# A two-layer cross-attention kernel: score weights read contiguously, VectorE's small jobs one to a slot, turned scores first in each slot

## The chip, the cores and the metric

The kernel runs on one NeuronCore of one Trainium2 chip. The metric is the device time of one execution in microseconds; of several executions the median is taken. Engines are called TensorE (PE in the rows; PEld is its weight load), VectorE (DVE), ScalarE (ACT), GpSimd (POOL) and SyncE (SP, which here issues nearly all DMAs).

## What is computed

Eight batches of a 512 x 512 input x pass through two gated layers of cross-attention to a context of 512 keys, each followed by a small network. Cut to what matters:

```python
def xattn(memory, query, heads, bias):            # per batch: query [512, 512], memory [512, 1024]
    k, v = split(memory); Q = query * dh ** -0.5  # dh = 512 / heads
    w = softmax(Q @ k.T + bias)                   # per head, over 512 keys
    return w @ v
x = x + tanh(g_xattn[0]) * xattn(ctx, layernorm(x), heads=16, bias=b + length mask)       # layer 0
x = x + tanh(g_ffn[0])   * tanh(layernorm(x) @ W0 @ W1 @ W2 + bias0)                     # "f"
x = x + tanh(g_xattn[1]) * xattn(ctx, layernorm(x), heads=8, bias=key mask)               # layer 1
x = x + tanh(g_ffn[1])   * quantised_ffn(layernorm(x))                                   # the second part of the program
```

## The kernel before

The program has two parts. `phase1` does everything up to the input y of the last network, `phase2` that network. The change lies in `phase1` and in the class `Plan` that orders it.

**Phases and slots.** A phase is one layer's attention for one batch: 16 phases, in the order (0,0), (0,1), (1,0), then (0,b), (1,b-1) for b = 2 to 7, then (1,7). A phase with layer 0 has 16 heads, one with layer 1 has 8. A phase has four groups g of four slots j; `BASE` gives each phase's first slot. `GAPS` puts 12 empty slots ahead of phase 2 and ahead of the last phase, since their queries come out of the phase just finished. Every engine runs through the slots in order and does, in each, what the plan lists for it. All five programs are written out ahead, and nothing is reordered at run time; engines wait for each other by semaphores.

**What a slot holds for TensorE** (`pe_steps`). (a) Score products "S" of block j of 128 queries against the 512 keys, one per head (four heads in layer 0; two in layer 1, each of two products), into a ring of three PSUM banks. Their only use is the row maximum, which VectorE takes (L580, `nmax`). The 128 queries are every fourth one: the weights are `qs[..., j:S:T]`. (b) Six slots later (`LAG_B`) the turned scores "ST", keys by queries, two products for each pair of heads in layer 0 and four in layer 1, into a ring of two pairs of banks; they hold the negative maximum as extra rows of qs. ScalarE takes the exponential of them (L500, `p`). (c) One slot later the product with the values "PV" (L405). (d) Odd products in the same ring of pairs (`x_job`): "qT" turns a normalised query tile, "fT" and "f" do the folded network of layer 0, "fold" multiplies its three weight matrices once. (e) At the end of a group "sums" (L452, column sums of the exponentials) and "back" (L461, turning the output), in the ring of three banks. Before the change S and ST alternate: S0, ST0, S1, ST1, S2, S3, PV, odd products, sums, back.

**VectorE** takes in each slot the maxima, at a group's end the split of the maxima into two parts and their transposition into `mx_rows` (L588 to L595), then for sums the inverse (L603, L605) and for back the scaled output (L615), and then the odd jobs the plan gives it: "stats" of a tile (L632, L634), "x_ffn" (L641, adding f), "y_max" (L647). `claim_dve` allows six odd jobs in a slot without scores or with layer 1's, and two in one with layer 0's. **GpSimd** adds pairs of exponentials (L702), does "rstd" (L712 to L717), the low parts of q and k (L727, L722) and "x_add" (L735). **ScalarE** also normalises (L541), copies a turned query twice into `cq` (L517, L518), and takes the value product (L508).

**The way of a query.** stats, rstd, norm, qT, the copies into the one buffer `cq`, q_low, then SyncE stores it (`q_store`) to DRAM, and `q_rows` reads it back for each group, split in high and low parts, into qs. Keys go the same way through `ck` (`k_load`, `k_store`, `k_rows`). `max_rows` writes mx_rows into rows 96 and 97 of qs by four DMAs (L844), at the end of the slot after the group's last; the group's first turned scores are two slots later. `weights` loads three matrices of 1 MB each in slot 0. The helpers `heads_of`, `stacks` and `norm_no` only look up which heads, parts of qs and tile a job takes.

## Time and profile before

| | |
|---|---|
| median of 3 runs | 2382.07 us (2375.41 to 2382.34) |
| the profiled execution | 2371.68 us, its span 2369.9 us, mean granted TensorE clock 0.938 |
| busy | TensorE 2060.0 us (87%), VectorE 1474.5 (62%), ScalarE 1172.5 (49%), GpSimd 986.6 (42%) |
| the part this document is about | 0 to 1413 us |
| the second part of the program | 1413 us to the end |
| DMA | 398.73 MB, mean 168 GB/s |

Times in the rows are microseconds from the start of the span unless marked ns. "Busy" of TensorE counts a product from its start to its modelled end, and products overlap: the distance between two starts is the better measure of what one costs. A bracket at the end of a row tells how long the engine was idle before it and what ended that.

### The profile page before, as it was taken

What the parts mean: (1) busy time and instruction counts of PE and PEld (TensorE: products, weight loads), DVE (VectorE), ACT (ScalarE), POOL (GpSimd) and SP (SyncE); (2) the same over time, 40 slices, a digit from 0 to 9 for tenths busy, and PEclk for the clock granted to TensorE, in tenths of its full rate; (3) what the DMA queues carried; (4) which work ended last, traced back from release to release, by engine and by line L of the source; (5) the groups of instructions that cost most, each with busy time, mean ns of one, the idle gap of its engine ahead of it and who ended that gap; (6) DMA issues with size and microseconds to landing.
All of it is one profiled execution on the core that took longest, in us unless ns stands there. A gap on an engine that the chain in (4) does not pass through costs nothing. (4 is left out here: it accounts for less than half of the span.)

```text
span 2369.9 us, 27630 instructions
## 1 busy us (share of the span) xinstructions
PE 2060.0 (87%) x9407; PEld 1376.3 (58%) x9407; DVE 1474.5 (62%) x2216; ACT 1172.5 (49%) x1307; POOL 986.6 (42%) x1002
## 2 busy tenths in 40 slices
PE   2799798998989989989999758999999898059999
PEld 1554354554545545545545427888888687048887
DVE  3476357557566576575764448677656689965554
ACT  2365345545446446454454222222257766965554
POOL 3365545747657558476555342111123366000000
PEclk9999799999989989999999878999999999579999
DMA  7861476665675586666630425556468847945542
GB/s 192 218 174 32 115 186 154 151 178 134 147 172 152 138 180 149 168 146 156 162 107 29 136 101 183 196 204 231 160 225 307 296 155 259 335 143 165 166 151 79
DMA packets 240304, 398.73 MB, mean 168 GB/s; under 512 B 20586, under 2 KB 110330, under 8 KB 239388
## 3 DMA queue, kind: packets, MB, share of 16 engines
q1 hardware_dynamic: 239588, 395.92, 57.8%
q8 instruction: 75, 1.23, 0.2%
q10 hardware_dynamic: 576, 1.05, 0.1%
q14 instruction: 65, 0.53, 0.1%
HBM read 242.92 MB, written 153.21 MB: 167 GB/s over the span
## 5 line engine op out<-in xcount | busy, mean ns | idle before, releaser
L580 DVE TENSOR_REDUCE nmax<-psum 128x1 f32<-128x512 f32 x768 | 501.8, 685 | 336.7 <-PE psum L373 333.0
L702 POOL TENSOR_TENSOR acc<-p 128x1024 f32<-128x1024 f32 x192 | 458.5, 2392 | 344.1 <-PE psum L452 217.3
L500 ACT ACTIVATE p<-psum,key_bias 128x1024 f32<-128x1024 f32 x384 | 415.9, 1111 | 332.9 <-PE psum L389 313.5
L373 PE MATMUL psum<-kT,qs 102*128 102x512 f32 (+1 forms) x1024 | 427.3, 485 | 68.7 <-DVE nmax L580 48.6
L373 PEld LDWEIGHTS psum<-kT,qs 102*128 102x128 f32 (+1 forms) x1024 | 292.1, 313 | 224.2 <-DVE nmax L580 179.4
L389 PE MATMUL psum<-qs,kT 98*128 98x512 f32 (+1 forms) x1024 | 319.6, 415 | 27.1 <-DMA qs<-mx_rows 11.2
L405 PE MATMUL psum<-p,v 128*32 128x512 f32 (+1 forms) x1536 | 291.9, 644 | 2.0 <-ACT p L500 1.9
L1303 PE MATMUL psum<-x_hl,gate_hl 128*128 128x512 f32 x1152 | 273.2, 396 | 4.9 <-issue 4.9
L1350 PE MATMUL psum<-w_hl,o_hl 128*128 128x512 f32 x1152 | 263.4, 391 | 4.8 <-issue 4.8
L1303 PE MATMUL psum<-x_hl,w_hl 128*128 128x512 f32 x1152 | 265.0, 392 | 1.8 <-ACT ev L1375 1.8
L1350 PEld LDWEIGHTS psum<-w_hl,o_hl 128*128 128x128 f32 x1152 | 217.7, 189 | 50.2 <-issue 4.9
L1303 PEld LDWEIGHTS psum<-x_hl,gate_hl 128*128 128x128 f32 x1152 | 216.8, 190 | 49.3 <-issue 5.3
L1303 PEld LDWEIGHTS psum<-x_hl,w_hl 128*128 128x128 f32 x1152 | 217.0, 189 | 48.4 <-ACT ev L1375 3.0
L389 PEld LDWEIGHTS psum<-qs,kT 98*128 98x128 f32 (+1 forms) x1024 | 199.2, 200 | 77.4 <-DMA qs<-mx_rows 17.6
L1375 ACT ACTIVATE ev<-psum 128x1024 f32<-128x1024 f32 x96 | 97.9, 1021 | 268.7 <-PE psum L1303 268.7
L1656 POOL TENSOR_SCALAR sig<-work 128x1024 uint16<-128x1024 f32 x96 | 129.3, 1356 | 185.4 <-ACT work L1395 166.0
L541 ACT ACTIVATE xn<-x,rstd 128x512 f32<-128x512 f32 x128 | 103.2, 811 | 133.7 <-POOL rstd L717 122.7
L1616 DVE TENSOR_TENSOR o_hl<-uq,o_hl 128x1024 fp32r<-128x1024 int16 x48 | 58.8, 1225 | 127.8 <-ACT o_hl L1457 127.8
L603 DVE STREAM_TRANSPOSE totals<-psum 128x512 f32<-128x512 f32 (+1 forms) x64 | 37.3, 583 | 158.3 <-PE psum L452 158.1
L432 PE MATMUL psum<-w_ffn,xnT 128*128 128x512 f32 x256 | 119.8, 611 | 0.0
L1395 ACT ACTIVATE work<-gate_q,numbers 128x1024 f32<-128x1024 int16 x96 | 106.7, 1143 | 13.9 <-POOL sig L1656 13.9
L1496 DVE TENSOR_REDUCE cols<-ev 128x1 f32<-128x1024 f32 x48 | 58.4, 1217 | 86.5 <-ACT ev L1375 86.5
(130 smaller groups left out, 2344.3 us busy)
## 6 DMA issues: line engine op xcount, KB each, us to landing
qs<-q_parts SPq DMA_DIRECT2D x192, 256.0 KB
raw_up<-up SPq DMA_DIRECT2D x90, 512.0 KB, 4.5
q_parts<-cq SPq DMA_DIRECT2D x122, 256.0 KB, 3.1
kT<-k_parts SPq DMA_DIRECT2D x96, 256.0 KB
gate<-ev SPq DMA_DIRECT2D x48, 512.0 KB, 3.6
work<-gate SPq DMA_DIRECT2D x48, 512.0 KB, 6.0
up<-ev SPq DMA_DIRECT2D x48, 512.0 KB, 3.0
x<-in_x SPq DMA_DIRECT2D x64, 256.0 KB, 3.9
```

The lines of the kernel that those rows point to most:

```text
L373: done = nc.tensor.matmul(d_bank(n), qs[0:K, g, k, j:S:T], kT[0:K, b % 2, 4 * g + k, :], start=(i == 0), stop=last)
L389: done = nc.tensor.matmul(pair(n)[:, i, :], kT[0:K, b % 2, 4 * g + k, P * kc:P * kc + P], qs[0:K, g, k, :], start=(m == 0), stop=last)
L405: done = nc.tensor.matmul(o_bank[w * h:w * h + w, :], v[:, b % 2, kc, P * g + w * h:P * g + w * h + w], p[:, n % P_RING, h, :], start=(kc ...
L432: done = nc.tensor.matmul(x_bank, xnT[:, c, :], w_ffn[:, c, :], start=False, stop=(c == C - 1))
L500: nc.scalar.activation(p[:, m % P_RING, 2 * pr:2 * pr + 2, :], pair(n), ACT.Exp, bias=key_bias[:, layer, b, kc:kc + 1]).then_inc(a_free, 1)
L541: nc.scalar.activation(xn_tile(n), x_tile(x_key(kind, ph, t)), ACT.Identity, bias=rstd[:, n % 4, 2:3], scale=rstd[:, n % 4, 1:2]).then_inc ...
L580: nc.vector.tensor_reduce(nmax[:, group(ph, g) % 2, col:col + 1], d_bank(n), AX.X, ALU.max).then_inc(d_free, 1)
L702: nc.gpsimd.tensor_tensor(acc[:, k, hs, :], p[:, m % P_RING, hs, :], p[:, (m + 1) % P_RING, hs, :], ALU.add).then_inc(acc_step, 1)
L1303: last = nc.tensor.matmul(place[:, half, :], weights[:, 2 * s + half, a, c, :], x_hl[:, par, b, c, :], start=(t == 0), stop=(t == len(term ...
L1350: last = nc.tensor.matmul(psum[:, 4 * (b % 2) + j, :], o_hl[:, z % 2, a, 512 * i + P * j:512 * i + P * j + P], down_hl[:, 2 * s + i, b_, : ...
L1395: nc.scalar.activation(sigmoid_place(q), gate_q[:, m, :], ACT.Sigmoid, scale=sc["gate_scale"][:, 0:1]).then_inc(sigmoid_done, 1)
L1656: nc.gpsimd.tensor_scalar(sig[:, q % SIGS, :], sigmoid_place(q), SIG, 1.0, ALU.mult, ALU.mult).then_inc(sig_done, 1)
```

## The change

1. `scores` takes block j as the contiguous columns `P * j:P * j + P` of qs. The layout of the maxima follows: VectorE's transposition writes `mx_rows` straight, and the DMAs of `max_to_rows` write pieces of 32 elements. In layer 1 `stacks` pairs the parts of qs as [0, 1] and [3, 2], so that the two last parts lie next to each other.
2. In a slot TensorE does ST0, S0, ST1, S1, S2, S3 (layer 1: ST, S0, S1), then PV and the rest.
3. `dve_room` allows VectorE, in slots of layer 0's scores from phase 3 on, one odd job in the first three slots of a group and none in the last (two in layer 1's and in the first phases). "back" goes a slot behind "sums"; x_add and the chains behind it go a slot later; y_max goes a slot later.
4. Query chains: turned queries stay three slots apart from phase 3 on; in phases 2 and 15 the steps of the chain follow in the same slot and `ck` serves as a second buffer beside `cq` (with the waits that this needs, one of them on SyncE ahead of the key load of batch 2). The queries of batch 1 come five slots later, those of later batches three slots earlier.
5. `GAPS` is 7, 7 instead of 12, 12. The weights are loaded in two steps, two matrices in slot 1 and one in slot 5; the fold starts in slot 6 instead of 4.

The diff; left out are the two places where the semaphore of the weights becomes one for each step:

```diff
@@ -52,8 +52,8 @@
         self.act, self.dve, self.pool, self.sp = (sem("held_" + e) for e in ("act", "dve", "pool", "sp"))
 
 
-GAPS = 12, 12
-FIRST_SLOT, PREP_SLOT, FOLD_SLOT, FOLD_END = -30, -8, 4, 15
+GAPS = 7, 7
+FIRST_SLOT, PREP_SLOT, FOLD_SLOT, FOLD_END = -30, -8, 6, 15
 LAG_B = 6
 SLOTS_A = 4 * G
 ROWS_QK, ROWS_MAX, ROWS_BIAS = 96, 98, 102
@@ -92,13 +92,14 @@
                 self.put(self.sp_end, s + 4 * g + 4, "max_rows", ph, g)
                 end = s + 4 * g + LAG_B + 5
                 self.put(self.d, end, "sums", ph, g)
-                self.put(self.d, end, "back", ph, g)
+                self.put(self.d, end + 1, "back", ph, g)
                 for k in (0, 1):
                     at = s + 4 * g + LAG_B + 2 * k + 2
                     for half in range(heads_of(ph) // 2):
                         self.put(self.pool, at + half, "add", ph, g, k, half)
         self.chains(0)
-        self.put(self.sp, FOLD_SLOT - 4, "weights")
+        self.put(self.sp, FOLD_SLOT - 5, "weights", 0)
+        self.put(self.sp, FOLD_SLOT - 1, "weights", 1)
         self.chains(1)
         at = FOLD_SLOT - 1
         for stage in (0, 1):
@@ -119,8 +120,16 @@
                     return slot
             slot += 1
 
+    def dve_room(self, slot):
+
+        if slot not in self.a:
+            return 6
+        if self.a[slot][0] < 3 or PHASES[self.a[slot][0]][0]:
+            return 2
+        return self.a[slot][2] < T - 1
+
     def claim_dve(self, slot, *what):
-        while len(self.dve.get(slot, [])) >= (6 if slot not in self.a or PHASES[self.a[slot][0]][0] else 2):
+        while len(self.dve.get(slot, [])) >= self.dve_room(slot):
             slot += 1
         self.put(self.dve, slot, *what)
         return slot
@@ -128,16 +137,18 @@
     def query(self, slot, ph, t, kind):
 
         at = self.claim_dve(slot, "stats", kind, ph, t)
-        self.put(self.pool, at + 1, "rstd", kind, ph, t)
-        self.put(self.act, at + 1, "norm", kind, ph, t)
-        at += 2
-        while any(self.x.get((s, k), "-")[0] == "qT" for s in (at - 1, at, at + 1) for k in (0, 1)) or (
+        later = ph not in (2, NP - 1)
+        self.put(self.pool, at + later, "rstd", kind, ph, t)
+        self.put(self.act, at + later, "norm", kind, ph, t)
+        at += later + 1
+        near = later * (1 if ph < 3 else 2)
+        while any(self.x.get((s, k), "-")[0] == "qT" for s in range(at - near, at + near + 1) for k in (0, 1)) or (
                 (at, 0) in self.x and (at, 1) in self.x):
             at += 1
         self.claim_x(at, ("qT", ph, t), (1, 0))
-        self.put(self.pool, at + 1, "q_low", ph, t)
-        self.put(self.sp, at + 2, "q_store", ph, t)
-        return at + 2
+        self.put(self.pool, at + later, "q_low", ph, t)
+        self.put(self.sp, at + later + 1, "q_store", ph, t)
+        return at + later + 1
 
     def chains(self, ph):
         layer, b = PHASES[ph]
@@ -152,7 +163,7 @@
                 self.put(self.sp, at + 3 if b else s - (14, 4, 3, -1)[g], "k_store", b, g)
                 self.put(self.sp, s + 4 * g - 6, "k_rows", b, g)
                 self.put(self.sp, s + 4 * g - 4, "v_load", b, g)
-            at = BASE[PHASE_OF[0, b - 1]] + 12 if b > 2 else 8 if b == 2 else s - 20 if b else s - 17
+            at = BASE[PHASE_OF[0, b - 1]] + 9 if b > 2 else 8 if b == 2 else s - 15 if b else s - 17
             for t in range(T):
                 step = 3 if b > 1 else 2 if b else 1
                 self.put(self.sp, at + step * t - 3 if b else FIRST_SLOT, "x_load", "q0", b, t)
@@ -162,19 +173,20 @@
             self.put(self.sp, s + 4 * g - 5, "q_rows", ph, g)
             if not layer:
                 self.put(self.sp, s + 4 * g - 5, "k_bias", b, g)
-        end = s + 4 * (G - 1) + LAG_B + 6 + 4 * (ph == 1)
+        end = s + 4 * (G - 1) + LAG_B + 7 + 4 * (ph == 1)
         for t in range(T):
             self.put(self.sp, end - 4 + t, "x_load", "l1" if layer else "l0", b, t)
             self.put(self.pool, end + t // 2, "x_add", ph, t)
         f_end = 0
         for t in range(T):
-            at = self.claim_dve(end + 1 + t // 2, "stats", "y" if layer else "f", ph, t)
-            self.put(self.pool, at + 1, "rstd", "y" if layer else "f", ph, t)
-            at += 1
+            later = ph not in (0, NP - 3, NP - 1)
+            at = self.claim_dve(end + later + t // 2, "stats", "y" if layer else "f", ph, t)
+            at += later
+            self.put(self.pool, at, "rstd", "y" if layer else "f", ph, t)
             self.put(self.act, at, "norm", "y" if layer else "f", ph, t)
             if layer:
                 self.put(self.sp, at + 1, "y_store", b, t)
-                self.claim_dve(at, "y_max", ph, t)
+                self.claim_dve(at + 1, "y_max", ph, t)
                 continue
             at = self.claim_x(max(at + 1, f_end), ("fT", ph, t), (0,))
             at = self.claim_x(at + 1, ("f", ph, t), (1, 0))
@@ -218,7 +230,7 @@
         a, b, v = self.a.get(s), self.b.get(s), self.v.get(s)
         score = [("S", *a, h) for h in range(heads_of(a[0]))] if a else []
         turned = [("ST", *b, k) for k in range(heads_of(b[0]) // 2)] if b else []
-        out = score[0:1] + turned[0:1] + score[1:2] + turned[1:2] + score[2:]
+        out = turned[0:1] + score[0:1] + turned[1:2] + score[1:]
         if v:
             out.append(("PV", *v))
         for k in (1, 0):
...
@@ -330,8 +342,12 @@
 
         return (p[:, 0, 0:2, :], p[:, 0, 2:4, :], p[:, 1, 0:2, :])[g - 1] if b == 0 and g else ck[:, :, :]
 
+    def q_place(ph, t):
+
+        return t if ph == 0 else 4 * (ph in (2, NP - 1) and t % 2)
+
     def q_both(ph, t):
-        return (p[:, 1, 2:4, :], p[:, 2, 0:2, :], p[:, 2, 2:4, :])[t - 1] if ph == 0 and t else cq[:, :, :]
+        return (cq[:, :, :], p[:, 1, 2:4, :], p[:, 2, 0:2, :], p[:, 2, 2:4, :], ck[:, :, :])[q_place(ph, t)]
 
     def q_stored(eng, ph, t):
 
@@ -339,10 +355,12 @@
 
     def q_place_free(eng, ph, t):
 
-        n = plan.Q["qT", ph, t]
-        if n >= T:
-            was = next(w for w, m in plan.Q.items() if m == (n - 1 if n > T else 0))
-            q_stored(eng, *was[1:])
+        n, k = plan.Q["qT", ph, t], q_place(ph, t)
+        before = [w for w, m in plan.Q.items() if m < n and q_place(*w[1:]) == k]
+        if before:
+            q_stored(eng, *before[-1][1:])
+        if k == 4:
+            eng.wait_ge(k_out[G - 1], 32 * (PHASES[ph - 1][1] + 1) if ph == 2 else 32 * B)
 
     def filled(eng, what):
 
@@ -354,7 +372,7 @@
 
     def stacks(ph, g, h):
 
-        return [2 * h, 2 * h + 1] if PHASES[ph][0] else [h]
+        return [3 * h, h + 1] if PHASES[ph][0] else [h]
 
     def pe_program(pe):
         def scores(ph, g, j, h):
@@ -370,7 +388,7 @@
             for i, k in enumerate(parts):
                 last = i == len(parts) - 1
                 K = ROWS_BIAS if last else ROWS_QK
-                done = nc.tensor.matmul(d_bank(n), qs[0:K, g, k, j:S:T], kT[0:K, b % 2, 4 * g + k, :],
+                done = nc.tensor.matmul(d_bank(n), qs[0:K, g, k, P * j:P * j + P], kT[0:K, b % 2, 4 * g + k, :],
                                         start=(i == 0), stop=last)
             done.then_inc(d_full, 1)
 
...
@@ -592,7 +610,7 @@
             if k:
                 was = divmod(k - 1, G)
                 dve.wait_ge(m_in[was[1]], max_rows(was[0]))
-            nc.vector.transpose(mx_rows[:, :].rearrange("p (a j) -> p j a", j=T), mx[:, :, :].bitcast(F32)).then_inc(m_step, 1)
+            nc.vector.transpose(mx_rows[:, :], mx[:, :, :].rearrange("p j c -> p (j c)").bitcast(F32)).then_inc(m_step, 1)
 
         def inverse(ph, g):
             n, k, hs = plan.D["sums", ph, g], group(ph, g), heads_of(ph)
@@ -775,6 +793,9 @@
             sp.dma_start(x[:, k, :], source).then_inc(x_in[k], 16)
 
         def k_load(b, g):
+            if b == 2 and g == 0:
+                for t in (1, 3):
+                    q_stored(sp, 2, t)
             if b == 1 and g == 0:
                 sp.wait_ge(k_out[0], 32)
             else:
@@ -840,9 +861,9 @@
         def max_to_rows(ph, g):
             hs, layer = heads_of(ph), PHASES[ph][0]
             sp.wait_ge(m_step, 3 * group(ph, g) + 3)
+            to = qs[ROWS_QK:ROWS_MAX, g, layer:4 - layer, :].bitcast(F32).rearrange("p h (j i a) -> p i h j a", j=T, i=4)
             for i in range(4):
-                sp.dma_start(qs[ROWS_QK:ROWS_MAX, g, layer::1 + layer, P * i:P * i + P].bitcast(F32),
-                             mx_rows[32 * i:32 * i + 2 * hs, :]).then_inc(m_in[g], 16)
+                sp.dma_start(to[:, i], mx_rows[32 * i:32 * i + 2 * hs, :].rearrange("c (j a) -> c j a", j=T)).then_inc(m_in[g], 16)
 
         def x_ffn_store(b, t):
             key = "x_load", "l0", b, t
@@ -872,16 +893,16 @@
             sp.dma_start(c_len.bitcast(I32), dram["itok_Bx1_68_817"].rearrange("b o -> (b o)").partition_broadcast(P)).then_inc(consts_in, 16)
             sp.dma_start(c_b1, dram["L1_xattn_b"].partition_broadcast(P)).then_inc(consts_in, 16)
 
-        def weights():
-            for out, name in ((w1t, "w1t"), (w2, "L0_ffn_aux_weight2"), (w0t, "w0t")):
-                sp.dma_start(out, dram[name].rearrange("(c p) d -> p c d", p=P)).then_inc(weights_in, 16)
+        def weights(stage):
+            for out, name in ((w0t, "w0t"),) if stage else ((w1t, "w1t"), (w2, "L0_ffn_aux_weight2")):
+                sp.dma_start(out, dram[name].rearrange("(c p) d -> p c d", p=P)).then_inc(weights_in[stage], 16)
 
         for s in plan.slots:
             for what in plan.sp.get(s, []):
                 if what[0] == "x_load":
                     x_load(*what[1:])
                 elif what[0] == "weights":
-                    weights()
+                    weights(*what[1:])
                 elif what[0] == "k_bias":
                     k_bias(*what[1:])
                 elif what[0] == "k_load":
```

## Rows read from the trace of the kernel before

**Rows 1.** stretches: length, busy us of PE, PEld, DVE, ACT, POOL; clock, DMA share, GB/s

```profile
373.30:693.40 320.10, 297.59 (x1392) 165.00 (x1388) 199.76 (x369) 165.75 (x201) 200.82 (x216) 0.95 0.62 155
...
373.30:1313.20 939.90, 874.31 (x4092) 483.16 (x4085) 575.37 (x1062) 482.51 (x578) 586.83 (x623) 0.95 0.59 144
1313.20:1360.50 47.30, 31.21 (x112) 20.53 (x112) 26.68 (x46) 12.11 (x14) 15.44 (x23) 0.78 0.50 140
...
0.00:97.00 97.00, 34.94 (x112) 24.43 (x112) 34.17 (x64) 25.46 (x42) 27.66 (x53) 1.00 0.85 218
...
266.40:373.30 106.90, 99.89 (x388) 58.21 (x392) 63.04 (x111) 40.58 (x52) 43.08 (x52) 0.90 0.76 179
```

**Rows 2.** weight loads of score (L373) and turned products (L389), 400 to 1300 us

```profile
L373 PEld LDWEIGHTS psum<-kT,qs x717: 307/309/337, 401.8 to 1283.1; 102*128 102x128 f32 x180
...
L389 PEld LDWEIGHTS psum<-qs,kT x728: 186/190/338, 403.6 to 1299.2; 96*128 96x128 f32 x93, 98*128 98x128 f32 x89
```

**Rows 3.** timeline of TensorE, 16 heads: start, duration, line, operation

```profile
703.20 0.73 PE L389 MATMUL psum<-qs,kT 98*128 98x512 f32 x2 [1.17 <-DMA qs<-mx_rows]
703.77 0.39 PE L373 MATMUL psum<-kT,qs 102*128 102x512 f32 x1
...
726.71 0.62 PE L373 MATMUL psum<-kT,qs 102*128 102x512 f32 x1
...
727.88 0.64 PE L389 MATMUL psum<-qs,kT 98*128 98x512 f32 x2
728.35 0.64 PE L373 MATMUL psum<-kT,qs 102*128 102x512 f32 x2
728.92 1.07 PE L405 MATMUL psum<-p,v 128*32 128x512 f32 x8
729.91 0.62 PE L373 MATMUL psum<-kT,qs 102*128 102x512 f32 x1
```

**Rows 4.** the same, 8 heads

```profile
615.68 0.86 PE L373 MATMUL psum<-kT,qs 96*128 96x512 f32 x2
...
618.90 0.86 PE L373 MATMUL psum<-kT,qs 96*128 96x512 f32 x2
```

**Rows 5.** timeline of VectorE, and TensorE's stalls behind it

```profile
660.74 0.82 PE L373 MATMUL psum<-kT,qs 102*128 102x512 f32 x1 [2.28 <-DVE nmax L580]
...
708.85 0.69 DVE L647 TENSOR_REDUCE yall<-xn 128x1 f32<-128x512 f32 x1 [2.53 <-ACT xn L541]
...
711.64 0.81 PE L373 MATMUL psum<-kT,qs 102*128 102x512 f32 x1 [2.16 <-DVE nmax L580]
...
727.61 2.47 DVE L580 TENSOR_REDUCE nmax<-psum 128x1 f32<-128x512 f32 x4
```

**Rows 6.** timeline of TensorE at the sums of groups, and of GpSimd

```profile
655.05 1.07 PE L452 MATMUL psum<-acc,ones 128*32 128x256 f32 x16
...
693.35 1.05 PE L452 MATMUL psum<-acc,ones 128*32 128x256 f32 x16
...
714.10 2.26 PE L452 MATMUL psum<-acc,ones 128*32 128x512 f32 x16
...
733.70 1.49 PE L452 MATMUL psum<-acc,ones 128*32 128x512 f32 x12
...
694.50 2.39 POOL L702 TENSOR_TENSOR acc<-p 128x1024 f32<-128x1024 f32 x1 [6.50 <-PE psum L452]
...
709.38 2.35 POOL L702 TENSOR_TENSOR acc<-p 128x1024 f32<-128x1024 f32 x1
```

**Rows 7.** timeline of SyncE's issues and of TensorE at the last gap

```profile
694.52 2.58 SPq L844 DMA_DIRECT2D qs<-mx_rows  x4
...
1326.14 2.95 PE L373 MATMUL psum<-kT,qs 96*128 96x512 f32 x6 [10.60 <-DMA qs<-q_pick]
```

**Rows 8.** timeline of SyncE and TensorE at the start

```profile
53.75 7.50 SPq L824 DMA_DIRECT2D q_parts<-cq  x2
...
74.68 1.09 PE L420 MATMUL psum<-ident,xn 128*128 128x128 f32 x4 [22.19 <-ACT xn L541]
```

4 lines of the change are left out of this document (2 added, 2 removed).

## The prediction, made before the changed kernel was run

> **What bounds the kernel now.** I read the busy shares by stretch first. From 373 to 1313 us six pairs of phases follow each other (one with 16 heads, one with 8); TensorE is busy 874.3 of 939.9 us there, VectorE 575.4, ScalarE 482.5, GpSimd 586.8 [rows 1]. TensorE bounds it, and what can go is of three kinds: its work, its idle time (65.6 us), and work done at the lower clock. The mean granted clock there is 0.95, between the two levels of 1.2 and 2.4 GHz, so a tenth of the time is at the low one; that costs up to 0.05 x 940 = 47 us. A pair is 160 us (two last 320.1 us [rows 1]). Phase two of the program (1413 us on) isn't touched: nothing from it.
>
> The first 97 us are bound by DMA: TensorE is busy 34.9 us with the queues at 0.85 of the time [rows 1]. The stretch 266 to 373 has clock 0.90, that of 1313 to 1360 is busy 31.2 of 47.3 us at 0.78 [rows 1].
>
> **Part 1, contiguous weights for the scores.** A score product takes its 128 weight columns out of qs with a step of four elements; its load takes 309 ns, while that of a turned score, 128 contiguous columns of the same type, takes 190 ns [rows 2]. The change makes the first contiguous. I take 190 for it. The nearest rows give the bounds 309 and 190; nothing suggests less.
>
> What it is worth is read in a slot. A slot of the 16-head phases now runs from 726.71 to 729.91, 3.20 us: 1.17 for S0, ST0 and S1, 0.47 for the two products of ST1 (0.235 each), 0.57 for two scores, 0.99 for the values [rows 3]. Of the 1.17, ST0 takes another 0.47 and S1, between turned ones, some 0.24, so S0 takes 0.46: its load lies bare behind the values product. The two scores, at 0.285 each, go at the pace of their loads; with 190 ns they go at the 0.235 of the turned ones. With turned scores first, the bare load is that of ST0: such a pair took 0.57 (703.20 to 703.77) [rows 3]. New slot: 0.57 + 0.24 + 0.47 + 3 x 0.235 + 0.99 = 2.97, a gain of 0.23. An 8-head slot is 3.22 us (615.68 to 618.90) [rows 4]: turned 0.57 + 0.47, four score products 0.93, values 1.01 give 2.98, a gain of 0.24. Of these the new order by itself, with loads of 309, gives only 0.07 (16 heads) and 0.04 (8 heads).
>
> The Trainium skill (SBUF — State Buffer, the cacheline note in Door 1) says that accesses within one 16-byte line go at full rate and that one may stride "for free" up to 4 fp32. Read so, the old step would be free and the load would stay at 309 ns; the rows above speak for the other reading, that each access opens a line. By that reading of the note the gain falls to that of the third rival.
>
> The other side of the layout: the maxima go to qs in runs of 32 elements (128 bytes) and no longer of 128 (512 bytes), four times as many pieces of the same bytes; the four DMAs are issued in 2.58 us [rows 7]. VectorE's transposition of them only writes in another order; cost nothing, between -0.1 and +0.3 us a group, hidden on VectorE. The Trainium skill (DMA: Bandwidth & Descriptors, Specifications) asks for at least 512 bytes for full rate, with a read-modify-write below; that speaks against the change, no row here prices it, and it is the mechanism of the fourth rival.
>
> **Part 2, VectorE's odd jobs spread.** Now they come in lumps in the 16-head phases. At 706 us VectorE waits 2.53 us for a normalised tile before its maximum y_max, which stood one slot behind its statistics; TensorE, with three score banks, stands 2.16 us [rows 5], then works at the low clock. The change allows one job in a slot and none in a group's last, moves y_max a slot back, and parts "back" from "sums". VectorE's need per four slots: 16 maxima as 4 x 2.47 [rows 5] = 9.9, split and inverses about 2.6, two or three jobs of 0.75 about 1.9, so 14.4 against TensorE's 4 x 2.97 + 2.4 (sums, back) + 0.6 (one turn) = 14.9. That is no longer much slack: the last score of a slot needs the bank of its first. The first starts 0.57 into the slot, is there about 0.4 later and reduced 0.69 later, at 1.66; the last would start at 1.77. So a job of 0.8 us, of which VectorE's idle 0.4 a slot takes half, holds TensorE some 0.3 us. I allow 15.5 for such a group.
>
> The groups of four slots, from sums to sums, now: two from 655.05 to 693.35 in 38.3 us, the third to 714.10 in 20.8, the fourth to 733.70 in 19.6 [rows 6].
> - The third can't fall to 15.5: GpSimd runs without a gap from 694.50 to 711.7 (four additions of 2.39, four x additions of 1.26, two rstd chains of 1.4) and the sums wait for its last addition [rows 6]. After, one rstd chain instead of two is left between: 1.15 + 9.5 + 5.0 + 1.4 = 17.1. Gain 3.7.
> - The fourth: 15.5, gain 4.1.
> - The first two: 2.28 us of stall at 660.74 [rows 5] and as much again, by estimate, for the low clock behind it and for ScalarE waiting for its one q buffer (query turns, now two slots apart, come three apart), and 8 x 0.235 of part 1. The last f product moves in from the group before and is even for the pair. Gain 6.4.
> - The other four groups of the pair: 4 x 0.235 each, 3.8.
> Sum 3.7 + 4.1 + 6.4 + 3.8 = 18.0. Against it stand waits that become longer. The turned scores come 0.46 earlier in a slot, right behind an f or turn product whose bank ScalarE is still emptying (about 0.3, some four times), and they meet the maxima: last issue ended at 697.10, the wait ended at 703.20 [rows 3, 7], so landing took 6.1 us behind the 256 KB loads. After, the last maximum of a group ends 3.55 into its slot and the split 0.85 later; the first turned score comes at 3 x 2.97 + 2.4 = 11.3; less 2.58 for the issue, 4.3 us are left for the landing. Two groups of a pair are loaded so: a wait of 1.8 where it is 1.17 now, 0.7 more for each. In all 2.6 per pair. Net 15.4 of 160, of which 7.5 is part 1. Top down: 8 of the 19 us that idle time and clock cost a pair. x 940/160: **-90 us**.
>
> **Part 3, start, two gaps, end.** Start: TensorE stands 22.19 us before 74.68, since ScalarE waits for a q store that is issued at 53.75 behind 3 MB of weights and needs 7.50 us for its issue alone [rows 8]. After, 2 MB go a slot later, 1 MB four slots later, and the queries of batch 1 five slots later, so 8 slots of scores are clear of it. But the queues are full until 95 us either way; what is gained is overlap, 0 to 20, I take **-10**. From 97 to 373: 48 slots x 0.235 = 11, and half of the idle time and the clock of 266 to 373 (7.0 and 0.10 x 107 = 11 [rows 1]), since the gap is five slots shorter with two q buffers in turn: **-20**. SP's new wait ahead of the key load of batch 2 is for stores long landed; nothing. End: the gap's 10.60 us wait for the query rows at 1326.14 [rows 7] goes, with most of the low clock; the query chain is done five slots before its scores, some 12 us for a store and a load that take about 12. **-18** with phase 15's slots (range 8 to 24). Moving "back" a slot costs no engine time; x_add on GpSimd and what follows on SP (x and y stores, the loads of the next rows) go one slot later with it, and no row shows anyone waiting for these stores.
>
> **Sum.** -90 - 10 - 20 - 18 = -138 on the profiled execution's 2371.7: 2234. The median of the runs shown is 10.4 above it, which I add: 2244.
>
> **The rivals.**
> 1. The stalls are only replaced. With 14.4 of 14.9 us VectorE has little slack, GpSimd is full in one group of seven, and a run of three scores uses all the banks. For it: the two figures; against it: VectorE's mean is 61% [rows 1]. Then 256 x 0.23 = 59 and some 15 from start and end remain: 2308.
> 2. All idle time and low clock of the pairs go: another 11 us a pair, 2180. Against it: GpSimd's chain and the DMA landings.
> 3. The change doesn't do what it says: loads stay at 309, another cause than the step. Loses 240 x 0.19 = 46: 2290.
> 4. Slower: the small pieces. If landing after the last issue takes 8 us in every group instead of 6 in the loaded ones, the first turned score of 60 groups waits some 3.8 us: 228 less 12 x 1.8 already charged is 206 against 138 won, 2450. It decides from some 2.7 us of wait a group, landing at 6.9 everywhere; the unloaded groups show no such wait now.
> 5. Gains and new waits cancel: within 0.3%.
>
> **How the numbers follow.** Forecast 0.60 (its own range 2205 to 2280), rival 1 0.20, rival 2 0.05, rival 3 0.07, rival 4 0.05, rival 5 0.03. Range 2192 to 2320: it leaves out rivals 2, 4 and 5 and a part of the first, under 0.2. A measurement of this kernel can tell 0.3% (7 us) from nothing; faster 0.92, same 0.03, slower 0.05.
>
> **What would show it.** The score's load at 190 ns. Three to four scores in a run at 0.23. A full slot at 3.0 us. A pair of phases at 145 us. Sums to sums near 15.5, with one group at 17. TensorE's idle time in the pairs from 65.6 us to under 35 and their clock at 0.98. A wait for mx_rows of a few tenths a group; if it is over 2 us at most groups, rival 4. If a score waits in each 16-head slot, rival 1. No TensorE gap over 10 us after 60 us but at the program's seam. The prediction is wrong if the load's time isn't the step's, or if the queues at the start, not the order, set the first 97 us.

## The result, and the profile after

The changed kernel takes 2347.08 us (median, 2341.67 to 2352.86), beside 2380.53 of the kernel before on the same chip: ratio 0.9871, 95% interval 0.9851 to 0.9891. It is 1.3% faster, 33 us. Forecast were 2244 us, with a range of 2192 to 2320: the sign was right, three quarters of the gain is missing, and the time lies outside the range.

The profiled execution has a span of 2350.0 us against 2369.9 before, at nearly the same mean clock (0.939 and 0.938). Where the 20 us are is seen by stretches that end at the same work, the sums of a phase's last group. First the kernel after (stretch: its length, busy us of PE, PEld, DVE, ACT, POOL; clock, DMA share, GB/s):

```profile
0.00:97.00 97.00, 33.00 (x92) 19.63 (x92) 34.54 (x64) 22.49 (x35) 25.42 (x48) 1.00 0.84 209
182.70:287.20 104.50, 83.16 (x368) 36.25 (x360) 44.30 (x76) 47.47 (x58) 57.60 (x57) 0.85 0.30 72
287.20:388.40 101.20, 91.60 (x384) 47.79 (x388) 63.38 (x109) 40.61 (x52) 43.49 (x52) 0.97 0.66 157
388.40:1225.00 836.60, 780.21 (x3796) 391.75 (x3788) 538.27 (x1006) 449.27 (x538) 545.46 (x576) 0.96 0.64 159
1225.00:1309.80 84.80, 74.88 (x304) 35.33 (x302) 28.16 (x59) 32.04 (x42) 38.34 (x48) 0.90 0.25 65
1309.80:1373.00 63.20, 58.02 (x272) 29.98 (x274) 35.88 (x68) 23.28 (x24) 28.46 (x28) 0.95 0.30 84
```

and the same work in the kernel before, where [rows 1] have other cuts:

```profile
180.10:266.40 86.30, 74.52 (x364) 34.70 (x358) 42.35 (x74) 46.55 (x57) 57.03 (x56) 0.95 0.17 45
373.30:1241.90 868.60, 806.72 (x3796) 448.11 (x3788) 546.56 (x1006) 452.01 (x539) 549.02 (x576) 0.95 0.62 152
1241.90:1313.20 71.30, 67.59 (x298) 35.05 (x297) 28.80 (x56) 30.49 (x39) 37.81 (x47) 0.98 0.14 44
1313.20:1393.00 79.80, 62.22 (x272) 36.31 (x272) 37.70 (x68) 24.95 (x27) 29.66 (x29) 0.87 0.34 97
```

The ledger: the start 182.7 - 180.1 = +2.6 us; phase 1 +18.2, at a clock of 0.85 and not 0.95; phase 2 -5.7; the eleven phases in the middle (five and a half pairs) -32.0; phase 14 +13.5; phase 15 with its gap -16.6. Together -20.0. The middle and phase 14 are the six pairs of the prediction: 921.4 us in place of 939.9, of which TensorE is busy 855.1 (874.3 [rows 1]). So all that they gained is TensorE's work; its idle time is 66.3 us (65.6 before) and its clock 0.95, as before.

In the middle the weight loads did what was forecast, 56 us less of PEld time. Here are the loads of score products (L391) and of turned ones (L407), with minimum, median and maximum in ns; the medians in [rows 2] were 309 and 190:

```profile
L391 PEld LDWEIGHTS psum<-kT,qs x724: 186/190/331, 400.5 to 1275.8; 96*128 96x128 f32 x96, 102*128 102x128 f32 x85
...
L407 PEld LDWEIGHTS psum<-qs,kT x740: 186/190/338, 400.1 to 1297.5; 96*128 96x128 f32 x94, 98*128 98x128 f32 x91
```

What ended TensorE's idle time (us in total, times, longest):

```profile
PE psum L407 <- DMA qs<-mx_rows: 45.0, 15, 17.7
PE psum L391 <- DVE nmax L598: 40.5, 45, 3.3
```

Before, these were 11.2 us (8 times) and 48.6 us (27 times). The maxima now land late: 17.7 us of the wait is at the start, 24.6 us in the six pairs (7.1 before). VectorE's maxima hold TensorE up more often, in smaller pieces.

A slot with two pairs of turned scores (727.74 to 730.92, 3.18 us, [rows 3] had 3.20), and one with one pair (672.92 to 676.58, 3.66 us; the same work took 3.21 before, 680.43 to 683.64):

```profile
727.74 0.72 PE L407 MATMUL psum<-qs,kT 98*128 98x512 f32 x2
728.31 0.39 PE L391 MATMUL psum<-kT,qs 102*128 102x512 f32 x1
...
729.01 0.99 PE L391 MATMUL psum<-kT,qs 102*128 102x512 f32 x3
729.93 1.07 PE L423 MATMUL psum<-p,v 128*32 128x512 f32 x8
730.92 0.50 PE L407 MATMUL psum<-qs,kT 98*128 98x512 f32 x1
...
672.92 1.21 PE L407 MATMUL psum<-qs,kT 96*128 96x512 f32 x4
673.97 0.84 PE L391 MATMUL psum<-kT,qs 102*128 102x512 f32 x3
675.15 0.49 PE L391 MATMUL psum<-kT,qs 102*128 102x512 f32 x1 [0.33 <-DVE nmax L598]
675.57 1.08 PE L423 MATMUL psum<-p,v 128*64 128x512 f32 x4
676.58 1.21 PE L407 MATMUL psum<-qs,kT 96*128 96x512 f32 x4
```

Three scores in a run need 0.92 us, 0.31 each. The fourth, where there is one, waits for one of the three banks. A slot of the 8-head phases takes 3.07 us (619.64 to 622.71) in place of 3.22.

Two places of each pair stand out. Where the last f product now meets the first 16-head slot (timelines of VectorE, GpSimd and TensorE), VectorE's addition of f takes 2.37 us, the maxima come behind it, TensorE stands 2.78 us, and the f product that took 3.7 us at the high clock takes 6.14, at a granted clock of 0.59 (662.8 to 668.8 us):

```profile
654.47 2.37 DVE L659 SCALAR_TENSOR_TENSOR x<-xn,gates,x 128x512 f32<-128x512 f32 x1
...
653.91 2.38 POOL L720 TENSOR_TENSOR acc<-p 128x1024 f32<-128x1024 f32 x1 [6.42 <-PE psum L470]
...
658.41 0.79 PE L391 MATMUL psum<-kT,qs 102*128 102x512 f32 x1 [2.78 <-DVE nmax L598]
...
662.81 6.14 PE L450 MATMUL psum<-w_ffn,xnT 128*128 128x512 f32 x8
```

The same 2.78 us stand in five pairs (at 501.87, 658.41, 819.62, 972.03 and 1128.07 us). The second place is the first group of a 16-head phase, where TensorE waits for the maxima. Their issue takes 7.55 us (2.58 in [rows 7]), and TensorE stands until 709.23, 10.7 us after the issue began (8.7 before, from 694.52 to 703.20):

```profile
698.53 7.55 SPq L866 DMA_DIRECT2D qs<-mx_rows  x4
...
709.23 1.22 PE L407 MATMUL psum<-qs,kT 98*128 98x512 f32 x2 [3.77 <-DMA qs<-mx_rows]
```

### The profile page after: what moved, and what is told of

Its sections match the earlier page's. It is cut to its first block and busy times, and to the rows that moved or that the text cites. A ratio compares the mean times of both kernels' runs of the same rounds, so it can differ in the third digit from the quotient of the medians.

```text
span 2350.0 us, 27632 instructions
## 1 busy us (share of the span) xinstructions
PE 2039.2 (87%) x9407; PEld 1298.6 (55%) x9407; DVE 1464.1 (62%) x2216; ACT 1170.0 (50%) x1307; POOL 981.2 (42%) x1002
## 5 line engine op out<-in xcount | busy, mean ns | idle before, releaser
L598 DVE TENSOR_REDUCE nmax<-psum 128x1 f32<-128x512 f32 x768 | 488.0, 682 | 292.5 <-PE psum L391 290.9
L407 PE MATMUL psum<-qs,kT 98*128 98x512 f32 (+1 forms) x1024 | 342.0, 438 | 63.2 <-DMA qs<-mx_rows 45.0
L391 PE MATMUL psum<-kT,qs 102*128 102x512 f32 (+1 forms) x1024 | 338.2, 425 | 65.1 <-DVE nmax L598 40.5
L407 PEld LDWEIGHTS psum<-qs,kT 98*128 98x128 f32 (+1 forms) x1024 | 179.9, 197 | 213.3 <-issue 67.5
L423 PE MATMUL psum<-p,v 128*32 128x512 f32 (+1 forms) x1536 | 286.6, 634 | 1.9 <-ACT p L518 1.9
L391 PEld LDWEIGHTS psum<-kT,qs 102*128 102x128 f32 (+1 forms) x1024 | 199.9, 197 | 158.3 <-DVE nmax L598 88.9
L450 PE MATMUL psum<-w_ffn,xnT 128*128 128x512 f32 x256 | 138.4, 691 | 0.0
```

The source lines that it names most:

```text
L391: done = nc.tensor.matmul(d_bank(n), qs[0:K, g, k, P * j:P * j + P], kT[0:K, b % 2, 4 * g + k, :], start=(i == 0), stop=last)
L407: done = nc.tensor.matmul(pair(n)[:, i, :], kT[0:K, b % 2, 4 * g + k, P * kc:P * kc + P], qs[0:K, g, k, :], start=(m == 0), stop=last)
L423: done = nc.tensor.matmul(o_bank[w * h:w * h + w, :], v[:, b % 2, kc, P * g + w * h:P * g + w * h + w], p[:, n % P_RING, h, :], start=(kc ...
L450: done = nc.tensor.matmul(x_bank, xnT[:, c, :], w_ffn[:, c, :], start=False, stop=(c == C - 1))
L598: nc.vector.tensor_reduce(nmax[:, group(ph, g) % 2, col:col + 1], d_bank(n), AX.X, ALU.max).then_inc(d_free, 1)
```

## The experiments

The kernel before, run beside these kernels, had medians of 2374.1 to 2376.8 us. In what follows "groups" are distances from one group's sums to the next, in us, averaged over five 8-head phases (the first four numbers) and over four 16-head phases (the last four); the group with the f products is the second. Before: 16.0, 32.1, 20.3, 18.4 | 20.8, 19.7, 16.5, 16.0, a pair of 159.8. After: 14.9, 30.8, 27.3, 16.2 | 20.4, 15.9, 15.3, 14.9, a pair of 155.7.

### The three parts apart: layout, order, plan

The kernel before with the contiguous layout alone:

```diff
-                done = nc.tensor.matmul(d_bank(n), qs[0:K, g, k, j:S:T], kT[0:K, b % 2, 4 * g + k, :],
+                done = nc.tensor.matmul(d_bank(n), qs[0:K, g, k, P * j:P * j + P], kT[0:K, b % 2, 4 * g + k, :],
```

with the writing of the maxima that belongs to it.

> The kernel before with part 1's contiguous score weights (and the layout of the maxima that goes with it) alone; order of the slot and plan as before. Theory A (the new order costs: three or four scores in a run meet three banks, and the load of the last stands behind the wait): the layout's own gain comes through, 256 slots x 0.22 = 56 us, about 2325, faster than the changed kernel's 2347. Theory B (the small pieces of the maxima land late and eat it): near 2350 to 2380, with TensorE's waits for mx_rows over 40 us.

Measured: 2374.41 us, ratio 0.999 (0.997 to 1.001). No gain at all. The middle, to be compared with 868.60 and 806.72 before:

```profile
374.00:1245.00 871.00, 790.68 (x3800) 393.06 (x3796) 544.09 (x1007) 452.17 (x539) 548.41 (x576) 0.94 0.61 151
```

TensorE has 16 us less work there than before and 18 us more idle time. A plain slot is 3.07 us (before 3.20), but it now arrives earlier at work that doesn't: where VectorE holds it before y_max it stands 4.65 us (2.16 in [rows 5]). Two scores in a run still take 0.56 us (698.55 is the start of this slot):

```profile
698.55 0.50 PE L373 MATMUL psum<-kT,qs 102*128 102x512 f32 x1
...
700.06 0.63 PE L373 MATMUL psum<-kT,qs 102*128 102x512 f32 x2
700.62 1.06 PE L405 MATMUL psum<-p,v 128*32 128x512 f32 x8
...
712.12 0.72 PE L373 MATMUL psum<-kT,qs 102*128 102x512 f32 x1 [4.65 <-DVE nmax L580]
```

So it was not the load of 309 ns that set the pace of two scores.

Layout and new order together on the old plan:

```diff
-        out = score[0:1] + turned[0:1] + score[1:2] + turned[1:2] + score[2:]
+        out = turned[0:1] + score[0:1] + turned[1:2] + score[1:]
```

> The kernel before with contiguous weights and the new order of the slot, plan as before. Theory A: a slot of 16-head scores and turned scores stays at 3.18 us and one beside 8-head turned scores goes from 3.2 to 3.66 (both read from the changed kernel), so against e1 some 0.2 x 10 + 0.65 x 6 = 6 us a pair are lost, 38 in all: about 2363. Theory B: like e1, within 5 us.

Measured: 2386.41 us, ratio 1.0033 (1.0016 to 1.0049); the order costs 12 us. The changed kernel with the order of before:

> The changed kernel with the old order of the slot (S0, ST0, S1, ST1, S2, S3). Theory A: about 40 us faster than the changed kernel, 2307, with 16-head slots at 2.98. Theory B: no change against 2347, since the waits for mx_rows remain.

Measured: 2330.05 us, 0.9797 (0.9779 to 0.9815); on the new plan the order costs 17 us. And the new plan alone, with old layout and old order:

> The changed kernel's plan (gaps, spacing of VectorE's jobs, weights in two steps, second q buffer) with strided weights and the old order. If the parts add (A): 2347 + 55 (layout) - 40 (order) = 2362, so the plan is worth 18 us of 2380, and not the 80 that the prediction gave it. B: the plan is worth more, under 2330, and the small pieces took it.

Measured: 2351.19 us, 0.9896 (0.986 to 0.9932). The plan alone brings 26 us (forecast: far more), and the layout, which brought 2 on the old plan, brings 21 on the new one (2351 to 2330). This kernel writes the maxima in 512-byte pieces and waits for them as long as the others, 51.5 us in all (49.4 with the 128-byte pieces, and 45.0 in the changed kernel):

```profile
PE psum L407 <- DMA qs<-mx_rows: 51.5, 15, 16.1
```

By the Trainium skill (DMA: Bandwidth & Descriptors, Specifications) pieces under 512 bytes pay a read-modify-write. On the new plan no cost of it reaches TensorE. On the old plan the layout alone raised the waits for the maxima from 11.2 to 15.6 us; TensorE also comes to them earlier there, and no run separates the two.

### Start and gaps

The first gap as before the change (in this and the next runs on the changed kernel with the order of before):

```diff
-GAPS = 7, 7
+GAPS = 12, 7
...
-        later = ph not in (2, NP - 1)
+        later = ph != NP - 1
```

and the same in the f chain of phase 0 and in `q_place`.

> The changed kernel with the order of before, and with the first gap of before too: 12 free slots ahead of phase 2 in place of 7, its chain of projection, gate and queries one step per slot, one place for the queries' split. With the order of before alone the changed plan took 2330 us, and its phases 1 and 2 ended 15.5 us later than before's (the sums of group 2,3 at 388.8 against 373.3 us), though the gap is five slots shorter. Theory A: packing the chain into the shorter gap is what costs: each step now waits for the step before it on another engine, and TensorE stands behind it. Then with before's gap the time falls by some 12 to 16, to about 2316 us (0.974 of before), and the sums of 2,3 are at 373 to 377 us. Theory B: the loss of phase 1 comes from the start (the fold two slots later and the weights in two steps), the gap is neutral: then the sums of 2,3 stay at 386 to 389 us plus up to 5 us for five more slots, 2330 to 2335 us in all.

Measured: 2330.16 us, 0.9821 (0.9799 to 0.9843), neither theory wholly. Phase 1 is 13.6 us shorter (92.0 against 105.6), phase 2 nine longer:

```profile
183.30:275.30 92.00, 74.78 (x368) 32.99 (x360) 40.59 (x74) 47.78 (x59) 58.42 (x57) 0.91 0.19 54
275.30:385.20 109.90, 98.28 (x388) 51.19 (x392) 64.55 (x111) 40.95 (x52) 43.64 (x52) 0.89 0.75 173
```

Shortening the first gap took the empty slots out of phase 2 and moved the idle time into phase 1; it is worth nothing.

The last gap as before:

> The changed kernel with the order of before, and with the last gap of before: 12 free slots ahead of phase 15 in place of 7, its chain one step per slot. I had put 18 us on the shorter gap. With the order alone the changed plan needs 145.9 us from the sums of 13,3 to those of 15,3, and before 151.1. Theory A: the shorter gap gained its 18 us, and phase 14 lost 13 of them elsewhere; then with before's gap the time rises by 15 to 20, to about 2347 us (0.987). Theory B: the gap was bounded by the chain of gate and queries and not by its slots, so that removing five empty slots gained little: then 2330 to 2337 us (0.980 to 0.983).

Measured: 2340.55 us, 0.9851 (0.9825 to 0.9878). From the sums of 13,3 to those of 15,3 (phase, group) it needs 157.2 us, and 145.9 with the short gap. The short gap makes phase 15 20.3 us shorter (62.7 against 83.0). Phase 14, up to whose last sums all seven empty slots and now the whole query chain stand, becomes 9.0 us longer (83.2 against 74.2). Net it is worth 11 us.

The weights behind the first maxima (compared with the kernel of the moved copies, below):

```diff
-FIRST_SLOT, PREP_SLOT, FOLD_SLOT, FOLD_END = -30, -8, 6, 15
+FIRST_SLOT, PREP_SLOT, FOLD_SLOT, FOLD_END = -30, -8, 8, 16
...
-        self.put(self.sp, FOLD_SLOT - 5, "weights", 0)
+        self.put(self.sp, FOLD_SLOT - 3, "weights", 0)
```

(the rows and bias of k of batch 1 two and one slots later, which that needs).

> The kernel with copies moved, and at the start the 2 MB of weights for the fold issued behind the first group's maxima (slot 5, not 1) and the fold begun in slot 8, not 6. The change issued them in slot 1; TensorE then stood 17.7 us at 80 us for the first maxima and 4.5 us more at 86 us, where before it stood 22.2 us at 74.7 us: no gain of the 10 us that I had forecast. Theory A: the first maxima wait for the 2 MB (7 to 8 us at 280 GB/s) and the rows behind them: then the first wait falls to under 10 us and the time by 6 to 10 against the kernel with copies moved alone. Theory B: it is bounded by the rows of q and k of the first groups, or the wait returns as a wait of the fold for its weights: then within 3 us of that kernel.

Measured: 2327.07 us, 0.9789 (0.9759 to 0.9819), against 2323.78, so no gain. The wait for the first maxima falls from 10.9 to 3.5 us, the longest wait for a query's copy rises from 5.9 to 8.2, and phase 0 ends 8.5 us later (189.9 against 181.4). The DMA share of the first 97 us is 0.84 to 0.85 before and after the change, and the order of the copies only decided who waits.

### Why the maxima land late

ScalarE issues the copies of the maxima on its own queue, at the end of its slot:

```diff
-                sp.dma_start(to[:, i], mx_rows[32 * i:32 * i + 2 * hs, :].rearrange("c (j a) -> c j a", j=T)).then_inc(m_in[g], 16)
+                act.dma_start(to[:, i], mx_rows[32 * i:32 * i + 2 * hs, :].rearrange("c (j a) -> c j a", j=T)).then_inc(m_in[g], 16)
```

> The changed kernel with the order of before, where the four copies of the maxima are issued by ScalarE on its own queue and not by SyncE behind the rows of k, q and v and the loads of x. With the order alone TensorE waits 49 us in all for the maxima to land in that kernel (11 us before the change), 17.7 us of it in one wait at 80 us. Theory A: they land late since they stand behind other copies in SyncE's queue: then the waits for the maxima fall under 15 us and the time falls by 25 to 35, to about 2300 us (0.967). Theory B: the DMA engines are loaded whatever the queue, or VectorE's last maximum is what is late: then the waits stay above 40 us and the time within 5 us of 2330. Against A works that ScalarE now spends the issue of 256 copies and waits for VectorE's transposed maxima before its next exponent; if that holds up turned scores, the time rises over 2340 us although the waits for the maxima fall.

Measured: 2379.52 us, 1.0017 (1.0002 to 1.0033), 49 us slower than with SyncE's queue. Theory A falls: the waits for the maxima rise to 70.9 us. ScalarE needs 0.6 us and more for each of the 256 issues, and copies whose last issue ended at 726.88 were still waited for until 733.57, 6.7 us, with only the three copies of the same group ahead of the last in its queue (timelines of ScalarE and TensorE):

```profile
724.59 2.29 ACTq L382 DMA_DIRECT2D qs<-mx_rows  x3
...
733.57 0.73 PE L414 MATMUL psum<-qs,kT 98*128 98x512 f32 x2 [3.88 <-DMA qs<-mx_rows]
```

Where the rest of the 49 us goes was not taken apart.

Other copies moved away from them, on top of the f products a slot earlier (below):

```diff
-                self.put(self.sp, s + 4 * g - 4, "v_load", b, g)
+                self.put(self.sp, s + 4 * g - 3, "v_load", b, g)
...
-            self.put(self.sp, s + 4 * g - 5, "q_rows", ph, g)
+            self.put(self.sp, s + 4 * g - 5 - (g > 0), "q_rows", ph, g)
```

> The kernel with the order of before and the f products a slot earlier (2323 us, 0.980), and besides two kinds of copies moved away from the maxima: the loads of v issued a slot later, behind the maxima's copies instead of ahead of them, and the rows of q (three copies of 256 KB) of groups 1 to 3 a slot earlier. In that kernel the wait for the maxima that ended at 694.64 us was 3.54 us, at the low clock for 5 us more, while 2.8 MB of other copies had been issued in the 8 us before theirs. ScalarE's own queue did not help (71 us of waits), so the queue is not the cause. Theory A: the 16 DMA engines are still moving what was issued before: with 1 MB less ahead the waits for the maxima, 43 us in all of which 16.7 at the start, fall to under 25, and with the low clock behind them the time falls by 20 to 35, to about 2295 us (0.967). Theory B: a maximum lands 7 us after its issue whatever is ahead, since it is a copy of many small pieces: then the waits stay above 38 us, and the time is 2318 to 2330.

Measured: 2323.78 us, 0.977 (0.9745 to 0.9794); the kernel without the move 2323.19. Theory A is right about the waits for the maxima (43.0 to 17.7 us) and wrong about the time: two other waits of the same place take over, for ScalarE's copy into `cq`, which waits for the store of the query before (6.3 to 22.3 us), and for ScalarE's exponentials, whose buffers GpSimd's additions free (8.3 to 17.7):

```profile
PE psum L407 <- ACT cq L536: 22.3, 12, 5.9
...
PE psum L407 <- DMA qs<-mx_rows: 17.7, 6, 10.9
PE psum L438 <- ACT p L518: 17.7, 12, 3.8
```

The first gap of before added to this:

> The kernel of the run before with the first gap of 12 slots and its chain as before the change. With the gap alone the sums of group 1,3 came 12.6 us earlier (275.3 against 287.9), those of 2,3 only 3.6, and the time did not change (2330 against 2330). Theory A: the gap's length is neutral, what the packed chain loses the shorter gap gives back: within 5 us of the run before. Theory B: the waits for the maxima that followed in phases 2 and 3 (2.7 us and 3.5 us at the low clock) had taken the gain: with these gone it shows, 8 to 12 us less than the run before.

Measured: 2321.74 us, 0.9763 (0.9728 to 0.9797), no difference in the median, though the span of its profiled execution is 12.6 us shorter than that of the run before. The two intervals overlap almost wholly and leave that open.

Last, one of three row copies left out, so that these rows are stale:

```diff
-            for k, part in enumerate((0, 1, 0)):
+            for k, part in enumerate((0, 1) if ph else (0, 1, 0)):
```

and likewise for the rows of k.

> The kernel with the order of before and the f products a slot earlier (2323 us, 0.980), in which one of the three copies of 256 KB that fill the rows of q (from phase 1 on) and of k (from the third batch on) is left out, so that this part of the scores is computed from stale rows: a price of DMA load, with no other change. It takes some 0.5 MB of 3 MB away per group where both run. Theory A: the stall of 3 to 4 us in the first group of each 16-head phase is the load of the 16 DMA engines: then the waits for the maxima (43 us, 16.7 of it at the start) fall under 24 us, no other wait for a copy takes their place, and the time falls by 20 to 35, to about 2295 us (0.966). Theory B: when this stall goes, GpSimd's chain of additions and residuals bounds that group anyway (the stalls are only replaced): then the waits fall but the time stays within 6 us of 2323.

Measured: 2313.46 us, 0.9736 (0.9717 to 0.9755), 10 us less than 2323.19. The waits for the maxima are 20.0 us, 17.0 of them at the start, so in the phases they are nearly gone; the first two groups of the 16-head phase take 18.6 and 16.4 us in place of 20.4 and 15.4, and the wait for ScalarE's exponentials grows from 8.3 to 23.7:

```profile
PE psum L438 <- ACT p L518: 23.7, 13, 3.8
...
PE psum L407 <- DMA qs<-mx_rows: 20.0, 6, 17.0
```

Both theories hold in part. The load of the DMA engines makes the maxima late, whichever queue they are in and however they are cut. Behind that wait stands GpSimd's chain: ScalarE's exponentials wait 21.6 us in all for its additions here (17.7 with all rows).

### What happens around the f products

The chain of f one slot earlier, so that no f product stands in a 16-head slot:

```diff
-        end = s + 4 * (G - 1) + LAG_B + 7 + 4 * (ph == 1)
+        end = s + 4 * (G - 1) + LAG_B + 7 + 4 * (ph == 1) - (not layer and ph > 1)
```

> The changed kernel with the order of before, and the chain residual, f product, queries of layer 1 begun one slot earlier from phase 3 on, so that all four f products stand in 8-head slots and none in the first 16-head slot. In the changed kernel that slot had a stall of 2.8 us behind VectorE's maxima, and its f product ran at the low clock (6.1 us against 3.7). Theory A: that clash of the fourth f product with 16-head scores is a cost of 4 to 5 us in each of six pairs: the time falls by 20 to 30, to about 2305 us (0.969). Theory B: the f product fills an idle time of TensorE wherever it stands, and the stall moves with VectorE's jobs: within 6 us of 2330 (0.980).

Measured: 2323.19 us, 0.9799 (0.977 to 0.9828), nearer to B. Groups 16.8, 32.3, 19.2, 15.4 | 20.4, 15.4, 15.5, 14.9: against the kernel without it (14.9, 30.1, 26.1, 16.2 | 19.7, 15.8, 15.5, 14.9) the third falls by 7 us and the first two rise by four. The stall of 2.78 us is still there, at 654.63. Its cause is then attacked: VectorE adds f ahead of the sums and the scaled output of its slot, and no longer in the loop behind them (the call there is left out).

```diff
+            for what in plan.dve.get(s, []):
+                if what[0] == "x_ffn":
+                    add_ffn(*what[1:])
             for what in plan.d.get(s, []):
                 (inverse if what[0] == "sums" else scaled)(*what[1:])
...
```

> The same kernel as that with the f products earlier, where VectorE adds the gated f ahead of the sums and the scaled values of its slot, not behind them. In that kernel the addition starts at 650.68 us, 0.56 us after GpSimd's addition that the sums release, and takes 2.37 us, where others of its kind take 0.74; the maxima of the first 16-head slot come behind it, and TensorE stands 2.78 us at 654.63. Theory A: the two engines share an access to SBUF, and VectorE waits until GpSimd's addition is over: placed ahead of the sums it takes 0.74 us, the stall of 2.78 us and the low clock behind it (1.9 against 1.1 us for the next turned scores) go in six pairs, 15 to 25 us in all, to about 2303 us (0.970). Theory B: the addition then waits for ScalarE's tanh with the sums behind it, or the stall moves into the next slot: within 6 us of 2323.

Measured: 2295.27 us, 0.9669 (0.9651 to 0.9687), 28 us less than the kernel without this edit, more than theory A had put on it. The first line is the addition in the kernel without the edit:

```profile
650.68 2.37 DVE L659 SCALAR_TENSOR_TENSOR x<-xn,gates,x 128x512 f32<-128x512 f32 x1
```

and these are from the kernel with it (VectorE, GpSimd, TensorE):

```profile
642.77 0.71 DVE L659 SCALAR_TENSOR_TENSOR x<-xn,gates,x 128x512 f32<-128x512 f32 x1
...
647.71 2.37 POOL L723 TENSOR_TENSOR acc<-p 128x1024 f32<-128x1024 f32 x1 [5.44 <-PE psum L470]
...
649.77 0.49 PE L391 MATMUL psum<-kT,qs 102*128 102x512 f32 x1 [0.33 <-DVE nmax L598]
```

The stall of 2.78 us has become 0.33, and the group with it 15.1 us (19.2). The middle was 811.50 us without the edit, with TensorE busy 760.73 at a clock of 0.97; with the edit it is

```profile
383.90:1174.50 790.60, 750.78 (x3796) 381.38 (x3788) 535.01 (x1006) 449.67 (x538) 548.44 (x576) 0.98 0.67 168
```

That is 21 us less, 11 of them TensorE's idle time and 10 its work, since it is at the high clock more. A pair is 145.9 us now; I had forecast 144.6 for the change. The edit does two things at once: the addition is no longer held behind GpSimd's (2.37 us become 0.71), and it stands where VectorE waited 4.79 us for the sums anyway, no longer between them and the maxima. How the 28 us divide between the two no run shows.

This edit with the first gap and the later loads of v together:

> The changed kernel with the order of before, the first gap of before, the f products a slot earlier, VectorE's gated addition ahead of the sums, and the loads of v a slot later, behind the copies of the maxima. Theory A: the stalls have causes of their own and their repairs add up: 5 us or so from the f products, 15 to 25 from the addition, 5 to 10 from the loads of v, together about 2290 us (0.964), pairs of phases at 144 to 147 us in place of 150. Theory B: what is taken from one stall comes back in the next wait of the same group: not under 2312 us (0.973), pairs of 149 us or more.

Measured: 2297.58 us, 0.968 (0.9651 to 0.971): no better than the edit alone. Pairs are as short (145.8 us), the first group of the 16-head phases stays at 21.0 us (20.7), and the waits for the maxima at 45.3 (44.6).

### What the new order costs

The new order only in slots with two pairs of turned scores, on the changed kernel:

> The changed kernel, but its new order (turned scores first, three scores in a run) only in slots with two pairs of turned scores; slots with one pair keep the order of before, score, turned scores, scores. The new order in all slots costs 17 us (2347 against 2330). Theory A: the cost arises in slots with one pair, where all four scores stand in a run behind the turned scores: VectorE gets its first score 0.6 us later, and the fourth score waits for a bank (0.33 us in the slot at 672.92 us, which took 3.66 us against 3.21 before). Then this kernel takes 2328 to 2334 us (0.980). Theory B: the run of three behind two pairs is as costly (its third score waits for a bank with its weights not yet loaded): then 2340 us or more (0.985).

Measured: 2346.10 us, 0.9863 (0.9831 to 0.9895), against 2330 with the order of before in all slots. That speaks for theory B. The two profiled executions look alike (span 2335.6 us, 2.1 less than that of the other, and groups that differ by 1 us at most), but they say little here: this one was the fastest of its four, the other the slowest of its four. On the mended plan (that of the last run) the four combinations gave a clearer answer. The new order in all slots:

> The run before with the new order in all slots (turned scores first, three or four scores in a run). The new order cost 12 us on the old plan, 17 us on the new one, and 16 us when it was left out of the slots with one pair of turned scores, though that kernel's profiled execution was as short as that without it. Theory A: it costs in each slot, since the score that is last in the run waits for one of three banks with its weights not yet loaded: 10 to 20 us slower than the run before. Theory B: the cost came from its coincidence with the stalls for the maxima's copies and VectorE, and is gone with these: within 5 us of the run before.

Measured: 2315.59 us, 0.975 (0.9734 to 0.9766), 18 us more than without. In slots with two pairs alone:

> The mended kernel (2297.6 us with the order of before in all slots, 2315.6 with the new order in all), with the new order in slots with two pairs of turned scores alone. Theory A: the cost of 18 us is in slots with one pair, where the scores come behind all turned scores: with the new order in all slots the groups with 16-head scores beside 8-head turned scores took 16.4 and 16.0 us in place of 15.1 and 14.8, the group with the f products 33.8 in place of 32.3, while the groups with two pairs took 18.7, 16.7, 15.3 and 14.9 in place of 21.0, 15.4, 15.5 and 14.9, 0.6 less per phase. Then this kernel takes 2290 to 2300 us (0.967). Theory B: the cost is in the slots with two pairs, as the timed run on the unmended plan had it: 2308 us or more (0.973).

Measured: 2297.88 us, 0.9672 (0.9651 to 0.9693), no cost. In slots with one pair alone:

> The complement of the run before: the new order in slots with one pair of turned scores alone. Theory A: 2312 to 2320 us (0.975), with the third and fourth groups of 8-head phases at 16.4 and 16.0 us. Theory B: 2296 to 2302 us (0.968).

Measured: 2308.02 us, 0.9717 (0.9701 to 0.9732), 10 us. So theory A holds there, with 10 of the 18 us. By groups, the third and fourth of the 8-head phases, which have such slots, take 1.3 and 0.8 us more than on the mended plan, and the second, with the f products, 1.5 more (33.8); the first of the 16-head phases takes 2.1 less. A slot with one pair, new order in all slots, is 3.65 us (659.79 to 663.44):

```profile
659.79 1.19 PE L407 MATMUL psum<-qs,kT 96*128 96x512 f32 x4
660.83 0.84 PE L391 MATMUL psum<-kT,qs 102*128 102x512 f32 x3
662.00 0.50 PE L391 MATMUL psum<-kT,qs 102*128 102x512 f32 x1 [0.33 <-DVE nmax L598]
...
663.44 1.20 PE L407 MATMUL psum<-qs,kT 96*128 96x512 f32 x4
```

and with the order of before 3.19 us (647.07 to 650.26):

```profile
647.07 0.50 PE L391 MATMUL psum<-kT,qs 102*128 102x512 f32 x1
...
648.35 0.97 PE L391 MATMUL psum<-kT,qs 102*128 102x512 f32 x3
...
650.26 0.66 PE L438 MATMUL psum<-ident,xn 128*128 128x128 f32 x4
```

With one score ahead of the four turned products VectorE has a second to free its bank. What the other 8 us of the new order are, when both kinds of slots have it, and why it cost 16 us in the slots with two pairs on the plan as it was changed, is open.

## Why the prediction was wrong, step by step

**The load: right.** The score's load fell from 309 to 190 ns, so the step was its cause. By the Trainium skill (SBUF — State Buffer, Door 1) one may stride for free up to 4 fp32. For this load, with its step of 4, that doesn't hold (309 against 190 ns).

**The slot of 2.97 us: the first step that failed.** I set the two scores at 0.285 us "at the pace of their loads" and counted on 0.235. With loads of 190 ns they still go at 0.28 (the layout alone), three in a run at 0.31. That term was mis-sized by 3 x 0.07 us = 0.2 a slot, nearly the whole gain of 0.23; measured is 3.18, and 3.07 without the order. The 8-head slot, forecast at 2.98, came at 3.07. What sets the 0.28 no run isolated. The worse omission: in six of the 32 slots of a pair (the turned scores run six slots behind) four scores stand beside one pair of turned ones. I never costed such a slot, and it went from 3.21 to 3.66 us.

**The order: wrong in sign.** I gave it 0.07 and 0.04 us of gain a slot. It costs 12 us on the old plan, 17 to 18 on the new and the mended one, 10 of the 18 shown to lie in the slots with one pair.

**VectorE's jobs: the stall that was to go stayed.** Group by group of the pair, forecast and measured: the fourth 15.5, and 15.9 came. The third 17.1, and 20.4 came, with a stall of 3.77 us and the low clock behind it (0.53 from 709 to 716 us); with a third of the row copies left out 18.6, nearer to GpSimd's bound. The first two 38.3 - 6.4 = 31.9, and 27.3 + 16.2 = 43.5 came: here the gain was lost. The failed step is the term of 6.4 us: it let the stall of 2.28 us at 660.74 go with the spreading of VectorE's jobs, and 2.78 us came in its place. Ahead of that stall the addition of f took 1.52 us at 657.65 in the trace of before; I had read the stall as VectorE's amount of work and passed over that number. Parting "back" from "sums" then took away the scaled output that stood ahead of the addition (0.75 us at 656.98), so that it begins 0.56 us after GpSimd's and no longer 1.41, and is held longer; this the timelines show, no run isolates it. The sentence that the last f product "moves in from the group before and is even for the pair" failed too, though less: taken out again, it leaves the stall as it is and makes the pair 3.2 us shorter (153.2 to 150.0). With the order of before, f a slot earlier and the addition moved, these groups take 15.1 + 15.2 = 30.3, under my 31.9 (though without an f product), and the pair 145.9 against 144.6. The other four: 75.9 came, 76.8 forecast. The six pairs then take 872.2 us, 67.7 less than before, where I had forecast 90 less and the change brought 18.5.

**The landing of the maxima: its part of the term of 2.6 us a pair was too small.** I had added 0.7 us for each of two groups, 1.4 a pair. The waits in the six pairs went from 7.1 to 24.6 us, 2.9 more a pair, before the clock. I had kept the landing at 6.1 us and the issue at 2.58, 8.7 in all, and 10.7 came. That the issue is now 7.55 of it is not the point: with f a slot earlier it took 3.03 us in the same place, and the wait still ended 10.8 us after it began. The new plan issues a query store and an x load just ahead of the maxima (696.20 and 697.25 us, the maxima at 698.53), which before stood 5.5 us and more ahead. Whether these make the difference no run tested by itself; with fewer row copies the waits went. Rival 4's mechanism, the small pieces, is not it: on the new plan 512-byte pieces wait as long.

**Start and gaps: mostly wrong.** Start -10 forecast, +2.6 came by the end of phase 0 (that "8 slots of scores are clear of it" only changed who waits, the first maxima instead of the first turn). For the rest to 373 us -20 forecast, +18.2 - 5.7 = +12.5 came: I took half the idle time for gained because five empty slots went, and forgot the chain over four engines that they hold. It now stands in phase 1, which the long gap makes 13.6 us shorter. At the end phase 15 came as forecast, -18 against -16.6, but the price was left out: phase 14, which belongs to the 90 us of the pairs, lost 13.5 us at a clock of 0.90, and 9.0 of these come back with the long gap. The two phases together gained 3.1 us.

**The rivals.** The first, "the stalls are only replaced", describes most of it: TensorE's idle time in the pairs is what it was. Its sign came, though only in the 16-head slots with one pair (a score waits 0.33 us). Its 2308 us was too low, since it still had the slot's gain of 0.23 and 15 us from start and end, and I gave it too little of a chance: the first gap, the weights at the start and the moved copies each only renamed a wait.

**The sum.** -90 - 10 - 20 - 18 = -138 forecast on the span; -18.5 + 2.6 + 12.5 - 16.6 = -20.0 came. The largest part missing is that of the pairs, 71 us, 9 of them through the short gap.

## What to carry to other kernels

Gains of a part do not add in a kernel that is written out in advance: the same layout gave 2 us on one plan (within the noise) and 21 on another, so cost a local gain only after asking what is late next in that very stretch. Before moving jobs between engines' slots, list each kind of slot that the new order meets, not the commonest. And take each long outlier of a short operation (2.37 us among 0.74) for a question of its own: one swap of two of VectorE's jobs was worth 28 us, nearly as much as the whole change; the changed kernel with the order of before, f one slot earlier and this swap takes 2295 us, 0.967 of before, where the change alone had 0.987.

## What the runs showed of the hardware

- VectorE's addition of two tiles in SBUF (0.71 to 0.74 us) takes 2.37 us when it begins 0.56 us after GpSimd's addition of two tiles in SBUF. In three places its end lies 0.54 to 0.55 us behind the end of GpSimd's (before: 658.62 and 659.17 us; after: 656.29 and 656.84; f a slot earlier: 652.51 and 653.05), whichever its start, and 0.53 to 0.57 us in all 137 places of the 20 traces where it starts inside such an addition: it is held, not slowed. The other way round GpSimd's is held: where VectorE's starts 0.11 us ahead (before: 635.12 and 635.23 us), VectorE's takes 0.74 us and GpSimd's 2.84 in place of 2.38. The Trainium skill (SBUF — State Buffer, Who interferes with whom) states that a VectorE instruction with two SBUF inputs and a GpSimd one that reads SBUF exclude each other, the second to issue waiting for the first; the traces agree, and weighing this rule could have put the stall into the forecast.
- TensorE waited for four copies of 4 KB on ScalarE's queue until 6.7 us after their last issue, beside another queue's copies (DMA share 1.08 by the profile from 720 to 727 us, 0.52 in the 6.7 us). The Trainium skill (DMA: Bandwidth & Descriptors, Queues, rings and completion order) says that an engine takes the queues in turn by packets, which would let one expect an earlier landing. What those 6.7 us consist of the traces do not show.
- The issue of the four small copies of the maxima on SyncE takes 2.65 us in most groups of the changed kernel and 5.9 to 7.6 in the second group of four 16-head phases, right behind other copies. With the order of before and f a slot earlier it is 2.65 to 3.03 in the same groups.
- Score products of 512 columns into different banks, each with its own wait, follow each other at 0.28 to 0.31 us, pairs of turned ones under one wait at 0.235, with loads of 190 ns in both. Why was not tested.
